# MLP residual of a fused convolution and attention layer: three engines share it, and the next image's input is loaded during the MLP

### What does this kernel compute?

```python
def layer(g):                       # g = group_norm(x, 32 groups)
    n1 = ln(g)                      # over channels
    t1, t2, t3 = (g + window_attn(n1, r) for r in (1, 2, 3))
    xc1  = relu(bn1(conv1x1(g)))
    pool = relu(bn2(conv1x1(mean(g, (2, 3)))))       # one vector per image
    tr = relu(bn3(conv1x1(concat(xc1, t1, t2, t3, broadcast(pool)))))
    return tr + mlp(ln(tr))
def mlp(x):                         # 256 -> 1024 -> 256 channels
    h = bn(gelu(conv1x1(x)))
    h = bn(gelu(depthwise3x3(h) + h))
    return bn(conv1x1(h))
out = x + layer(group_norm(x))
```

### What does the change do?

The input is now loaded into `xs`, a float32 view of `n1` (read last by the MLP's up projections), and normalised from there into `g`. The load of image b+1 is issued in strip 7 of image b, once the last up projection has finished. The normalisation goes by chunks of 512 columns, each raising `g_ready`; the pooled branch starts from a semaphore of its own (`pg_ready`) ahead of it, and its second half moves on TensorE behind chunk 1 of the front (`pool_out`) and on VectorE behind the front (`branch_bias`). In the MLP ScalarE adds the bias to `xr` in place after tile 4, GpSimd adds `xr` and `acc` into `obv` after tile 5, and VectorE does one operation per channel half.

```diff
+        xs = n1[:].rearrange("p s a r w -> p (s a r w)").bitcast(F32).rearrange("p (t n) -> p t n", t=CT)
 # SyncE
+            def input_in(b):
+                for t in range(CT):
+                    sp.dma_start(xs[:, t, :], xv[b, :, t, :]).then_inc(x_in, 16)
+            def residual(b, s, k0, k1, ahead=False):
                 sp.wait_ge(fin_done, (b * TAIL_STRIPS + s) * CT + START)
                 row = s * CH_ROWS - 1 + k0
                 for t in range(CT):
                     sp.dma_start(xr[:, t, k0:k1, :], x4[b, :, t, bass.ds(row, k1 - k0), :]).then_inc(xr_in, 16)
+                if ahead:
+                    sp.wait_ge(c1_ready, (b + 1) * NCH * HT + START)
+                    input_in(b + 1)
                 sp.wait_ge(fin_done, (b * TAIL_STRIPS + s + 1) * CT + START)
...
-                sp.wait_ge(setup_v, 3)
-                sp.wait_ge(fin_done, b * TAIL_STRIPS * CT + START)
-                for t in range(CT):
-                    sp.dma_start(g[:, t, :], xv[b, :, t, :]).then_inc(x_in, 16)
 # GpSimd; called behind low2(b, 5, s)
+            def sums(b, s, k0, k1):
+                f = b * TAIL_STRIPS + s
+                for t in range(CT):
+                    pool.wait_ge(out_sent, f * (CT * 16) + START)
+                    pool.wait_ge(xr_biased, f * CT + t + 1 + START)
+                    nc.gpsimd.tensor_tensor(obv[:, t, k0:k1, :], xr[:, t, k0:k1, :], acc[:, t, bass.ds(s * CH_ROWS - 1 + k0, k1 - k0), :],
+                                            ALU.add).then_inc(xr_added, 1)
 # TensorE
-                pe.wait_ge(g_ready, b + 1 + START)
+                pe.wait_ge(pg_ready, b + 1 + START)
...
+            def pool_out(b):
                 pe.wait_ge(pool_done, b + 1 + START)
...
+                    if c == 1:
+                        pool_out(b)
...
-                        pe.wait_ge(res_done, f * CT + START)
+                        pe.wait_ge(fin_done, f * CT + START)
 # VectorE
-                        last = v.bn_stats(st[:, t, c, :], g[:, t, c * CHUNK:(c + 1) * CHUNK])
+                        last = v.bn_stats(st[:, t, c, :], xs[:, t, c * CHUNK:(c + 1) * CHUNK])
...
-                for t in range(CT):
-                    last = v.tensor_scalar(g[:, t, :], g[:, t, :], gr[:, t:t + 1], gnb[:, t:t + 1], ALU.mult, ALU.subtract)
-                step(last)
-                v.tensor_tensor(pg, pin, gr, ALU.mult).then_inc(g_ready, 1)
+                v.tensor_tensor(pg, pin, gr, ALU.mult).then_inc(pg_ready, 1)
+                for c in range(NCH):
+                    for t in range(CT):
+                        cols = slice(c * CHUNK, (c + 1) * CHUNK)
+                        last = v.tensor_scalar(g[:, t, cols], xs[:, t, cols], gr[:, t:t + 1], gnb[:, t:t + 1], ALU.mult, ALU.subtract)
+                    last.then_inc(g_ready, 1)
...
+            def branch_bias(b):      # called behind front(b)
...
                     for t in range(CT):
                         o_ = obv[:, t, k0:k1, :]
-                        dve.wait_ge(out_sent, (f - ago) * (CT * 16) + START)
+                        dve.wait_ge(xr_added, (f - ago) * CT + t + 1 + START)
                         v.scalar_tensor_tensor(o_, bank[5 + t][:, k0 * W:k1 * W].rearrange("p (r w) -> p r w", r=k1 - k0), f3[:, t:t + 1],
-                                               acc[:, t, bass.ds((s - ago) * CH_ROWS - 1 + k0, k1 - k0), :], ALU.mult, ALU.add).then_inc(res_done, 1)
-                    dve.wait_ge(xr_in, (f + (1 - ago)) * (CT * 16))
-                    for t in range(CT):
-                        o_ = obv[:, t, k0:k1, :]
-                        dve.wait_ge(res_done, (f - ago) * CT + t + 1 + START)
-                        v.scalar_tensor_tensor(o_, o_, fb[:, t:t + 1], xr[:, t, k0:k1, :], ALU.add, ALU.add).then_inc(fin_done, 1)
+                                               o_, ALU.mult, ALU.add).then_inc(fin_done, 1)
 # ScalarE; `high` waits for g_ready chunk by chunk; called behind gelu2(4)
+                def input_bias(k0, k1):
+                    act.wait_ge(xr_in, (f + 1) * (CT * 16))
+                    for t in range(CT):
+                        x_ = xr[:, t, k0:k1, :]
+                        fn(x_, x_, ACT.Identity, bias=fb[:, t:t + 1]).then_inc(xr_biased, 1)
```

More of the change, by code:

```diff
@@ L384, in build @@
         affine_done, n1_high = sem("affine_done"), sem("n1_high")
-        g_high, g_low, xc_low = sem("g_high"), sem("g_low"), sem("xc_low")
+        pg_ready, g_high, g_low, xc_low = sem("pg_ready"), sem("g_high"), sem("g_low"), sem("xc_low")
         n_done, n1_done = sem("n_done"), sem("n1_done")
@@ L399, in build @@
         c1_ready, gelu1_done, h_done, tap_done, shift_done = sem("c1_ready"), sem("gelu1_done"), sem("h_done"), sem("tap_done"), sem("shift_done")
-        gelu2_done, c2_ready, res_done, fin_done, xr_in, out_sent = sem("gelu2_done"), sem("c2_ready"), sem("res_done"), sem("fin_done"), sem("xr_in"), sem("out_sent")
+        gelu2_done, c2_ready, xr_biased, xr_added, fin_done, xr_in, out_sent = sem("gelu2_done"), sem("c2_ready"), sem("xr_biased"), sem("xr_added"), sem("fin_done"), sem("xr_in"), sem("out_sent")
         n2_high, n2_stored = sem("n2_high"), sem("n2_stored")
@@ L485, in _ @@
             sp.wait_ge(border_out, 3 * 4 * HALO * 16)
-            def residual(b, s, k0, k1):
+            def input_in(b):
+                for t in range(CT):
+                    sp.dma_start(xs[:, t, :], xv[b, :, t, :]).then_inc(x_in, 16)
+            def residual(b, s, k0, k1, ahead=False):
                 sp.wait_ge(fin_done, (b * TAIL_STRIPS + s) * CT + START)
@@ L539, in _, with image @@
             AHEAD = NV - 3
-            with sp.Fori(0, B) as b:
-                sp.wait_ge(setup_v, 3)
-                sp.wait_ge(fin_done, b * TAIL_STRIPS * CT + START)
-                for t in range(CT):
-                    sp.dma_start(g[:, t, :], xv[b, :, t, :]).then_inc(x_in, 16)
+            def image(b, last):
                 sp.wait_ge(out_sent, b * (TAIL_STRIPS * CT * 16) + START)
@@ L578, in _ @@
                 residual(b, 0, 1, CH_ROWS)
-                with sp.Fori(1, NCH) as s:
+                with sp.Fori(1, NCH - 1) as s:
                     residual(b, s, 0, CH_ROWS)
+                residual(b, NCH - 1, 0, CH_ROWS, ahead=not last)
                 residual(b, NCH, 0, 1)
+            input_in(0)
+            with sp.Fori(0, B - 1) as b:
+                image(b, False)
+            image(B - 1, True)
             sp.wait_ge(out_sent, B * TAIL_STRIPS * CT * 16 + START)
@@ L585, in _ @@
         def _(pool):
-            for q in (g_low, xc_low, h_done, own_low, h2_low, shift_done, hs_zero, qd_zero, keys_zero, kb_in, weights_low, t_low):
+            for q in (xr_added, g_low, xc_low, h_done, own_low, h2_low, shift_done, hs_zero, qd_zero, keys_zero, kb_in, weights_low, t_low):
                 pool.sem_inc(q, START)
@@ L623, in shift @@
                 nc.gpsimd.tensor_copy(hs[:, m, 0:2, 1:W + 1], hs[:, m, CH_ROWS:KB, 1:W + 1]).then_inc(shift_done, 1)
+            def sums(b, s, k0, k1):
+                f = b * TAIL_STRIPS + s
+                for t in range(CT):
+                    pool.wait_ge(out_sent, f * (CT * 16) + START)
+                    settle()
+                    pool.wait_ge(xr_biased, f * CT + t + 1 + START)
+                    settle()
+                    nc.gpsimd.tensor_tensor(obv[:, t, k0:k1, :], xr[:, t, k0:k1, :], acc[:, t, bass.ds(s * CH_ROWS - 1 + k0, k1 - k0), :],
+                                            ALU.add).then_inc(xr_added, 1)
             def strip(b, s, rows, fresh, before, after):
@@ L629, in strip @@
                         low2(b, m, s, *rows)
+                        if m == 5:
+                            sums(b, s, *rows)
                     return
@@ L1058, in _ @@
         def _(dve):
-            for q in (stats, g_ready, pool_done, tb3_done, rs_done, n_done, n1_high, n1_done, acc_init, *freed, max_done,
-                      rec_done, norm_done, tap_done, res_done, fin_done, rs2_done,
+            for q in (stats, pg_ready, g_ready, pool_done, tb3_done, rs_done, n_done, n1_high, n1_done, acc_init, *freed, max_done,
+                      rec_done, norm_done, tap_done, fin_done, rs2_done,
                       n2_done, n2_high, n2_stored, t_high):
@@ L1169, in group_norm @@
                 step(v.tensor_tensor(gnb, gm, gr, ALU.mult))
-                v.tensor_tensor(pin, mv[:, :, 0], gm, ALU.subtract)
-                for t in range(CT):
-                    last = v.tensor_scalar(g[:, t, :], g[:, t, :], gr[:, t:t + 1], gnb[:, t:t + 1], ALU.mult, ALU.subtract)
-                step(last)
-                v.tensor_tensor(pg, pin, gr, ALU.mult).then_inc(g_ready, 1)
+                step(v.tensor_tensor(pin, mv[:, :, 0], gm, ALU.subtract))
+                v.tensor_tensor(pg, pin, gr, ALU.mult).then_inc(pg_ready, 1)
[4 more added lines that the diff above has]
+                    last.then_inc(g_ready, 1)
                 dve.wait_ge(pool_ready, b + 1 + START)
```

(18 more changed lines are left out.)

### What does the profiler show before the change?

How to read it: one execution, slowest core, us unless ns; L and a number is a source line. 1 busy time by engine, 2 the same in 40 slices (tenths; PEclk the granted TensorE clock), 3 DMA queues, 4 the chain that set the end, 5 groups by cost and what they waited for, 6 DMA issues and landing times.

```text
span 4823.9 us, 113210 instructions
## 1 busy us (share of the span) xinstructions
PE 4039.0 (84%) x35576; PEld 2437.8 (51%) x35576; DVE 3663.3 (76%) x7343; ACT 3079.5 (64%) x5980; POOL 2915.8 (60%) x3717
## 2 busy tenths in 40 slices
PE   2889997799489999779948999978985799986897
PEld 1357765344236766534423667643332477764343
DVE  4767776699677777579966777758996677775898
ACT  0478887455248888745525888864553588885554
POOL 0357778466336777746623777865662377784665
PEclk6999999899699999989979999989997999998998
DMA  4044443000114444300011444420001244441000
GB/s 164 4 96 99 98 105 79 31 22 26 59 21 97 100 98 100 88 13 26 26 50 33 99 102 98 98 75 13 26 27 50 51 98 101 98 99 57 22 26 23
DMA packets 474252, 313.15 MB, mean 65 GB/s; under 512 B 264932, under 2 KB 453344, under 8 KB 470240
## 3 DMA queue, kind: packets, MB, share of 16 engines
q1 hardware_dynamic: 473696, 306.31, 24.9%
HBM read 148.18 MB, written 74.60 MB: 46 GB/s over the span
## 4 chain that ended last, share of the span: by engine, by line
PE 50%; ACT 18%; DVE 12%; issue 11%; POOL 4%; SPq 2%; DMA 2%; ACTq 0%; DVEq 0%; POOLq 0%
PE bank L1014 8%; PE bank L902 7%; PE bank L1027 6%; PE bank L998 6%; DVE bank L1350 4%; PE bank L917 4%; ACT work L1454 3%; ACT work L1453 3%; PE bank L886 3%; ACT room L1460 2%; ACT keys L1491 2%; ACT work L1496 2%; ACT work L1473 2%; PE bank L814 2%; PE bank L908 2%
## 5 line engine op out<-in xcount | busy, mean ns | idle before, releaser
L670 POOL TENSOR_TENSOR work<-work 100x512 f16<-100x512 f32 x836 | 966.4, 1156 | 550.5 <-ACT work L1454 509.3
L1350 DVE SCALAR_TENSOR_TENSOR bank<-keys,dw_w,bank 128x512 f32<-128x512 f32 (+2 forms) x1696 | 1175.2, 704 | 98.3 <-PE bank L1014 45.8
L917 PE MATMUL bank<-n,qkv_w 128*128 128x512 f16 x2352 | 582.0, 384 | 81.9 <-DVE keys L1253 41.3
L1231 DVE TENSOR_REDUCE mx<-bank 128x4 bf16<-128x400 f32 x836 | 480.7, 575 | 153.8 <-PE bank L859 135.7
L1014 PE MATMUL bank<-keys,room 128*128 128x512 f16 (+1 forms) x2304 | 544.5, 382 | 12.7 <-POOL keys L609 12.3
L1027 PE MATMUL bank<-room,keys 128*128 128x512 f16 (+2 forms) x1728 | 409.0, 377 | 157.8 <-POOL room L616 151.3
L1241 DVE TENSOR_TENSOR work<-bank,rec 64x128 f32<-64x128 f32 x1672 | 482.7, 289 | 40.5
L1460 ACT ACTIVATE room<-bank 4x512 f16<-4x512 bf16 x836 | 493.4, 590 | 22.3 <-PE bank L865 1.9
L1453 ACT ACTIVATE work<-bank 100x512 f16<-100x512 f32 x836 | 495.3, 593 | 15.0 <-PE bank L886 4.1
L658 POOL COPY work<-keys 128x400 f16<-128x400 f16 x836 | 443.9, 531 | 96.2 <-DVE keys L1253 96.2
L1454 ACT ACTIVATE work<-bank 100x512 f32<-100x512 f32 x836 | 498.3, 596 | 0.0
(11 more groups left out here) (161 smaller groups left out, 7653.8 us busy)
## 6 DMA issues: line engine op xcount, KB each, us to landing
work<-vimg SPq DMA_DIRECT2D x836, 101.6 KB
vimg<-work SPq DMA_DIRECT2D x384, 130.0 KB, 2.6
room<-work SPq DMA_DIRECT2D x512, 64.0 KB, 2.0
room<-work SPq DMA_DIRECT2D x288, 72.0 KB, 2.1
g<-x_dram SPq DMA_DIRECT2D x8, 2048.0 KB, 10.1
room<-work SPq DMA_DIRECT2D x512, 32.0 KB, 2.0
room<-x_dram SPq DMA_DIRECT2D x56, 256.0 KB, 3.1
out_dram<-room SPq DMA_DIRECT2D x56, 256.0 KB, 2.2
```

The lines of the kernel that those rows point to most:

```text
L670: nc.gpsimd.tensor_tensor(ph[n % 3][:, 1], pb[n % 3], ph[n % 3][:, 0], ALU.subtract).then_inc(weights_low, 1)
L917: last = mm(to[:, :], qkv_w[:, s0, task.r - 1, k, col:col + P], n1[:, s1, k, y:y + (QB - 1) * r + 1:r, :], start=(m == 0), stop=(m == 5))
L1350: last = v.scalar_tensor_tensor(sums, win, dw_w[:, m, k:k + 1], sums, ALU.mult, ALU.add)
```

### How long did it take before?

| | |
|---|---|
| time, median of 3 (lowest to highest) | 4820.01 us (4816.23 to 4825.82) |
| profiled execution: its own time, its span | 4825.77 us, 4823.9 us |
| TensorE busy | 4039.0 us (84%) |
| VectorE busy | 3663.3 us (76%) |
| ScalarE busy | 3079.5 us (64%) |
| GpSimd busy | 2915.8 us (60%) |
| mean granted TensorE clock | 0.933 |

### What happened to the run time?

New time over old: 0.9772, so faster.

The changed kernel takes 4708.39 us (median of 4, 4705.9 to 4715.92) against 4818.39 us on the same chips: a ratio of 0.9772, 95% interval 0.9755 to 0.9789. Its profiled execution took 4705.9 us with a span of 4703.7 us.

A forecast was written before the change was run, and what follows sets the result against it. The prediction took VectorE to bound the MLP's strips, busy 75.3 of 82.1 us over two strips. It summed 42 us from the MLP and 68 us from the input's side to 110 us: 4710 us, between 4672 and 4742 us.

The forecast's parts named there:

- VectorE bounds the strip, and the second residual operation lies on its path: MLP: VectorE is the bound; removing its second residual operation frees 1.7 us a strip, 1.2 us net, 42 us over 36 strips.
- GpSimd's additions stand between two tiles and make its next low half late: MLP: two GpSimd additions of about 1.16 us each may delay its next low half about 1 us, partly felt by TensorE.
- The stand-still of 16.9 us before the statistics is gone: Between images: VectorE's 16.9 us wait for the input disappears with the load made in strip 7.
- By chunks and with the pooled branch moved, the centring starts 8 us earlier: Behind the statistics: centring starts about 7.6 us after their end instead of 15.7 us, so 8 us less.
- The moved pooled branch gives back some 3 us later in the front: Front: the pooled branch, moved later, costs some 3 us there, against the 8 us gained at the centring.
- the 3 us set aside for the moved steps: Input side: a little taken off for the moved steps, lowering that side's saving from 71 to 68 us.
- The rival: MLP: 3.7 us of ScalarE and GpSimd work in series per strip, VectorE's saving hidden: 133 us outweighs 68, 4885 us; slower: 0.03.

### Why was the prediction near, and which of its terms were not?

The main cause of the measured fall of 110 us is three separate savings, each shown by a run or a trace. The three-engine residual shortened the MLP by 9.3 us an image, 37 us in all; with it alone the kernel took 4786.1 against 4821.6 us, 35 us less. The hidden input load cut VectorE's idle time between images from 17.0 to 2.9 us on average, 42 us over three boundaries; with the load issued late again and all else changed, the time rose from 4708.4 to 4754.9 us. The earlier start of the centring, 18.0 instead of 25.3 us behind the start of the statistics, is 29 us over four images. The forecast, 4710 us, had the main mechanisms right, but it came as near as 2 us by luck: terms that missed cancelled.

- *VectorE bounds the strip, and the second residual operation lies on its path.* So it was: before, VectorE waited only 1.08 of a strip's 41.03 us, and with the new residual a strip took 39.96 us. The forecast took 1.7 us for the second operation and 1.2 us a strip as saved; from its start to the next tap the operation took 1.46 us, and 1.07 us came. The forecast also counted 36 strips alike, though four of them have one row. So 37 us came in place of 42.
- *GpSimd's additions stand between two tiles and make its next low half late.* This is where the rest of the 1.46 us went. The two additions took 1.27 us each (1.16 forecast). TensorE waits 1.65 us for that half, and VectorE then 0.33 us at the taps and 1.18 us at the residual of each strip; before it waited 1.08 us, at the residual only. With the same additions spread over two earlier tiles, and ScalarE's bias ahead of them, a strip took 38.74 us and the kernel 4675.3 us, 33 us less than the change itself (36 us in the MLP of the two traces).
- *What the forecast left out: TensorE's clock.* With the additions spread, a strip is 2.3 us shorter than before, more than the 1.46 us of the operation taken out. Before, TensorE waited 2.75 us for the first down projection of a strip, and the twelve multiplications behind that wait took 4.29 us at a mean granted clock of 0.60, which lies between its two levels, 1.2 and 2.4 GHz. In the changed kernel the wait is 1.14 us, and the twelve take 2.60 us at 1.00, the upper level. From the end of that wait to the next residual, a strip took 30.78 us before, 31.16 us as the change stands, where the waits behind the additions use this gain up, and 29.94 us with the additions spread. No run changed the clock alone.
- *The stand-still of 16.9 us before the statistics is gone.* This step missed: 14.1 us went on average, and 2.9 us remained. Behind the old wait for the input, VectorE's jump to the top of the image loop had been hidden; with the input there, it showed as 2.7 to 3.1 us for which the profile names no wait. With VectorE's loop written out four times the statistics started right behind the last residual. The Trainium skill (Runtime: NRT & Kernel Launch, section Instruction fetch mechanics) says that a taken branch whose target lies outside the fetched window must wait for a fetch before execution goes on. The trace agrees with that as far as it goes: the engine stood still for 3 us after the jump and not at all without it; that the time is a fetch is not shown.
- *By chunks and with the pooled branch moved, the centring starts 8 us earlier.* It was 7.3 us. With the normalisation whole again, 3.5 us of them were lost; the other 3.8 us are the moved pooled branch's by what is left, not by a run of its own.
- *The moved pooled branch gives back some 3 us later in the front.* This step missed too: the front took 98.1 us on average after and 99.3 us before. In the chain of waits the eight multiplications of the branch's second half took TensorE 0.79 us behind chunk 1, where they had taken 1.87 us ahead of the front, and VectorE's three small operations take half a microsecond, not 3.7 us.

The jump made the kernel slower than forecast by 3 x 2.9 = 9 us, the smaller MLP saving by 5 us, and the centring, at 7.3 for 8 us, by 3 us, 17 us in all. The give-back of 4 x 3 us and the 3 us set aside for the moved steps, neither of which is seen, returned 15 us of it. The rival, in which ScalarE's and GpSimd's 3.7 us of work lay in series on every strip and the time became 4885 us, had the right place but not the size: GpSimd's part cost VectorE under half a microsecond of added waiting a strip; behind ScalarE's part GpSimd waited 0.67 us, but it waited once more for other work before its additions, so this did not reach VectorE.

Open: the front, the attention and the second layer norm are together 11 us shorter in the trace after. In the trace before they differ by 5.5 us between images, so no cause is given for the 2.7 us an image. The two profiled executions lie 120 us apart and the medians 110 us, so these 11 us need not be the change's.

### What carries over to other kernels?

Work taken off the bounding engine still sits in another engine's order: put it where that engine's next result is not awaited, and split it, before counting the saving as whole; here earlier places, one addition each, were worth 33 us, about as much as the new residual itself had brought. When a long wait is removed, ask what was hidden behind it; a jump to the top of a long loop was, at 3 us a turn. A large transfer whose target is free early can be issued before the stage that is to hide it ends; here the MLP took 345.5 us with the input's load in it and 346.0 us without.

### What did the runs show of the hardware that was not expected?

A tiny VectorE operation can last as long as the GpSimd operation beside it. In the timeline of the kernel before, three operations on 128x2 elements, part of the pooled branch, ran while GpSimd made its low half:

```profile
1300.91 4.20 POOL L686 TENSOR_TENSOR room<-g,room 128x1024 f16<-128x1024 f32 x2 [26.95 <-ACT room L1407]
1301.43 0.16 DVE L1178 TENSOR_TENSOR ps<-bank,small 128x2 f32<-128x2 f32 x1 [2.04 <-PE bank L774]
1301.62 1.43 DVE L1179 TENSOR_TENSOR ps<-ps,vec 128x2 f32<-128x2 f32 x1
1303.09 2.05 DVE L1180 TENSOR_SCALAR ps<-ps 128x2 f32<-128x2 f32 x1
1305.19 1.87 PE L780 MATMUL bank<-ps,room 128*128 128x1 f32 x8 [3.80 <-DVE ps L1180]
```

In the changed kernel the same three run clear of it:

```profile
1274.20 0.15 DVE L1210 TENSOR_TENSOR ps<-bank,small 128x2 f32<-128x2 f32 x1
1274.38 0.16 DVE L1211 TENSOR_TENSOR ps<-ps,vec 128x2 f32<-128x2 f32 x1
1274.58 0.17 DVE L1212 TENSOR_SCALAR ps<-ps 128x2 f32<-128x2 f32 x1
```

The one that reads a bank and one SBUF operand took 0.16 us in both; those that read two SBUF operands, or go from SBUF to SBUF, took 1.43 and 2.05 us beside GpSimd, the last ending at 1305.14 us, with GpSimd at 1305.11 us. TensorE's last multiplications of the branch (L780) wait for them, and the centring comes behind, so that was 3 us of each image. In the same way the chunked normalisation has a median of 0.54 us, but 2.34 us where GpSimd's low half runs beside it. The Trainium skill (SBUF — State Buffer, section SBUF: two separate sides) calls the port pair that the two engines share "an exclusive lock, not a bandwidth split", for a VectorE operation in a two-port mode, or with two SBUF inputs beside a GpSimd operation that reads SBUF. The rows agree as far as they go: the last of the three operations ends with GpSimd's second one. In which mode it ran is not shown.

Also, TensorE's granted clock was higher with the shorter waits: 0.92 over the MLP before, 0.96 to 0.97 after, and 0.96 with the new residual alone, where 1.00 is 2.4 GHz and 0.50 is 1.2 GHz. The six down multiplications of a strip's first tile, before and after:

```profile
1215.74 2.55 PE L1027 MATMUL bank<-room,keys 128*128 128x512 f16 x6 [2.75 <-POOL room L616]
```

```profile
1160.35 1.47 PE L1057 MATMUL bank<-room,keys 128*128 128x512 f16 x6 [1.14 <-POOL room L627]
```

Behind the wait of 2.75 us they ran at a mean granted clock of 0.55, behind the wait of 1.14 us at 1.00.
